# Edge sums beside a sort: marks and resets given separately, features turned one group sooner, rows copied one tick later

**Trace summary.** The page is one execution under the profiler, slowest core; times in us unless marked ns, Lnnn a source line. Parts: engine busy times, 40 slices in busy tenths (PEclk is TensorE's granted clock), DMA queues, the critical chain, the costliest instruction groups (busy, mean ns, idle before and its releaser), DMA issues. The chain is left out here.

```text
span 5609.3 us, 58135 instructions
## 1 busy us (share of the span) xinstructions
PE 3471.0 (62%) x12138; PEld 1998.7 (36%) x12138; DVE 3724.3 (66%) x4203; ACT 1750.8 (31%) x3281; POOL 3543.1 (63%) x3662
## 2 busy tenths in 40 slices
PE   3556668784555555555555543777777777777750
PEld 2334445533333333333333322444444444444430
DVE  9988987753333333333333343988888888888865
ACT  1233334472111111112111211444444444444430
POOL 5440005246777777777777767777777777777762
PEclk8566667795666666666666665777777777777765
DMA  8675658743444444444444422444444444444430
GB/s 198 216 189 199 198 144 246 216 36 94 118 119 118 118 118 119 118 118 118 120 117 118 118 59 63 105 103 104 103 104 103 104 103 104 103 103 104 104 70 20
DMA packets 1375894, 678.01 MB, mean 121 GB/s; under 512 B 1051502, under 2 KB 1254896, under 8 KB 1374836
## 3 DMA queue, kind: packets, MB, share of 16 engines
q1 hardware_dynamic: 1099526, 341.45, 26.1%
q0 software_dynamic: 116880, 124.33, 11.9%
q10 hardware_dynamic: 159390, 211.24, 10.8%
HBM read 344.06 MB, written 332.55 MB: 121 GB/s over the span
## 5 line engine op out<-in xcount | busy, mean ns | idle before, releaser
L1491 POOL DMA_INDIRECT got<-tabg,ix x1568 | 1481.7, 945 | 487.2 <-issue 477.4
L1685 POOL DMA_INDIRECT got<-tabg,ix x1568 | 1482.0, 945 | 477.6 <-issue 477.6
L1589 DVE TENSOR_TENSOR_SCAN own<-mk,own,p_first 128x512 f32<-128x512 bf16 x195 | 248.8, 1276 | 1006.2 <-PE p_first L170 1001.8
L1511 PE MATMUL p_inter<-hid,W 128*128 128x512 f32 x392 | 393.0, 1105 | 568.0 <-DVE run L1597 568.0
L177 PE MATMUL p_out<-ident,run 128*128 128x128 f32 (+1 forms) x3136 | 678.2, 366 | 72.7 <-DVE run L492 52.0
L177 PEld LDWEIGHTS p_out<-ident,run 128*128 128x128 f32 (+1 forms) x3136 | 563.7, 218 | 431.5 <-issue 361.5
L163 PE MATMUL p_got<-ident,got 128*128 128x128 f32 (+1 forms) x784 | 179.4, 370 | 493.8 <-DMA got<-tabg,ix 493.1
L1543 ACT ACTIVATE gate<-p_gate,BF 128x512 f32<-128x512 f32 x196 | 134.7, 687 | 989.3 <-PE p_gate L1513 984.6
L492 DVE TENSOR_TENSOR_SCAN run<-p_mk,run,feat 128x512 f32<-128x512 f32 x302 | 370.3, 1267 | 35.4 <-ACT feat L600 28.0
L607 ACT ACTIVATE rows<-p_out 128x512 f32<-128x512 f32 x392 | 228.7, 597 | 522.6 <-PE p_out L177 495.0
L1819 DVE TENSOR_TENSOR_SCAN top<-p_reset,top,logit 128x512 f32<-128x512 f32 x195 | 248.4, 1274 | 182.3 <-ACT logit L1794 181.9
(11 more groups left out here) (343 smaller groups left out, 6921.2 us busy)
## 6 DMA issues: line engine op xcount, KB each, us to landing
t<-rows ACTq DMA_DIRECT2D x195, 512.0 KB
first<-start SPq DMA_DIRECT2D x780, 128.0 KB
t<-rows ACTq DMA_DIRECT2D x195, 288.0 KB
got<-tabg,ix POOLq DMA_INDIRECT x3136
start<-zeros SPq DMA_DIRECT2D x100, 500.0 KB
ea<-in_ea_dram SPq DMA_DIRECT2D x390, 128.0 KB
mk<-marks SPq DMA_DIRECT2D x780, 64.0 KB, 2.7
start<-zeros SPq DMA_DIRECT2D x195, 256.0 KB
```

Source lines behind the costliest of these rows:

```text
L1491: nc.gpsimd.indirect_dma_start(got[s][0:g.p, cc, h, :], None, tabg, bass.IndirectOffsetOnAxis(ap=ix[0:g.p, g.n, h, cc:cc + 1], axis=0)).th ...
L1511: nc.tensor.matmul(p_inter[s][:, 0:g.w], W2[:, :], hid[s][:, 0:g.w], start=True, stop=True).then_inc(mixed, 1)
L1589: nc.vector.tensor_tensor_scan(own[s][:, 0:g.w], mk[m][:, 0:g.w], p_first[s][:, 0:g.w], prime[:, 0:1] if g.zero else own[1 - s][:, W - 1:W ...
L1685: nc.gpsimd.indirect_dma_start(got[s][0:g.p, cc, h, :], None, tabg, bass.IndirectOffsetOnAxis(ap=ix[0:g.p, g.n, h, cc:cc + 1], axis=0)).th ...
```

**Timings so far.**

| | before |
|---|---|
| time, median of 3 runs | 5613.73 us (5606.17 to 5618.64) |
| the profiled execution: own time, span | 5610.99 us, 5609.3 us |
| busy over the span: PE, DVE, ACT, POOL | 3471.0 (62%), 3724.3 (66%), 1750.8 (31%), 3543.1 (63%) us |
| the scans of L492, 58.7 to 1107.6 us | x302 + x88 + x2, about 1.26 us each |
| VectorE busy, 58 to 813 us (beside and just after the sort) | 701 of 755 us |
| VectorE busy, 813 to 1109 us (after it) | 229 of 296 us |

**Task.**

```python
E, D = 200000, 64                       # edges, features; edges sorted by col
col = edge_index[1]
agg_sum = jax.ops.segment_sum(edge_attr, col, num_segments=n)
agg_max = jax.ops.segment_max(edge_attr, col, num_segments=n)
cnt = jax.ops.segment_sum(jnp.ones((E, 1)), col, num_segments=n)
agg_max = jnp.where(cnt > 0, agg_max, 0.0)
agg_mean = agg_sum / jnp.maximum(cnt, 1.0)
h = jnp.concatenate([x, agg_sum, agg_max, agg_mean, u[batch]], axis=1)
...
```

**Patch.** Features are turned at lag 0 as before, but all else of a group comes a tick later: marks and resets at lag 1, the turns back at lag 2, in the order mark, sums back, reset, maxima back. The marks of a group wait for the sum scan of the group before, its resets for the maximum scan; each has a semaphore, which VectorE waits on before its own scan. The input loads wait on the resets (`floored`). The alternation of banks after the sort is gone: one pair throughout. Before a turn of the keys at tick t, TensorE and ScalarE now go through tick t+1. ScalarE copies rows at lag 2. The last wait of the last turn is dropped with the banks.

```diff
--- before.py
+++ after.py
@@ -395,7 +395,6 @@
     beside = scans_beside(steps)
     ticks_of_turns = [beside[i] for i in turns_at]
     SORTED = max(n for n in beside if n is not None) + 1
-    ALONE = ticks_of_turns[-1] + 1
     with Stage(nc) as c:
         ka, kb = (sb(c, n, [P, SF]) for n in ("ka", "kb"))
         wn_cleared, wn_in = sem(c, "wn_cleared"), sem(c, "wn_in")
@@ -411,23 +410,22 @@
         step, turned_keys, back, split, sorted_out = (sem(c, n) for n in ("step", "turned_keys", "back", "split", "sorted_out"))
         ea_in = [sem(c, f"ea_in{i}") for i in range(AHEAD)]
         stored = [sem(c, f"stored{i}") for i in range(2)]
-        turned, spread, feats, summed, maxed, rowed, drained = (
-            sem(c, n) for n in ("turned", "spread", "feats", "summed", "maxed", "rowed", "drained"))
-        scanned = (summed, maxed)
-        alone_banks = (p_keys, p_mk) if ALONE % 2 == 0 else (p_mk, p_keys)
+        turned, marked, floored, feats, summed, maxed, rowed, drained = (
+            sem(c, n) for n in ("turned", "marked", "floored", "feats", "summed", "maxed", "rowed", "drained"))
+        scanned, spread = (summed, maxed), (marked, floored)
 
         def keys_at(turn):
 
             return (kb, ka) if turns_at[turn] % 2 == 0 else (ka, kb)
 
-        def between_turns(eng, groups, turn, alone):
+        def between_turns(eng, groups, turn):
 
             a = 0
             for t, at in enumerate(ticks_of_turns):
-                run_ticks(eng, a, at + 1, groups)
+                run_ticks(eng, a, at + 2, groups)
                 turn(t)
-                a = at + 1
-            run_ticks(eng, a, NG + 1 + max(lag for lag, _ in groups), alone)
+                a = at + 2
+            run_ticks(eng, a, NG + 1 + max(lag for lag, _ in groups), groups)
 
         indexed = sem(c, "indexed")
         filled = []
@@ -436,7 +434,7 @@
             def _(sp):
                 def load(g):
                     s, row = g.slot(AHEAD), snapped(sp, g.row)
-                    wait_from(sp, spread, g.n - AHEAD + 1)
+                    wait_from(sp, floored, g.n - AHEAD + 1)
                     for h in range(2):
                         sp.dma_start(ea[s][0:g.p, :, h, :], by_edge(ea64, h, row, g.w)).then_inc(ea_in[s], 16)
                     sp.dma_start(mk[s][:, :, 0:g.w], marks[0][:, :, ds(row, g.w)]).then_inc(ea_in[s], 16)
@@ -481,15 +479,14 @@
             def _(dve):
                 def scan(g):
                     s = g.slot(2)
-                    dve.wait_ge(spread, g.n + 1)
                     dve.wait_ge(feats, g.n + 1)
                     wait_from(dve, rowed, 2 * g.n - 2)
-                    banks = alone_banks[g.n % 2] if g.n >= ALONE else p_mk
                     for kind, (op0, op1, initial) in enumerate(((ALU.mult, ALU.add, 0.0), (ALU.add, ALU.max, NEG))):
+                        dve.wait_ge(spread[kind], g.n + 1)
                         if not g.zero:
                             dve.wait_ge(scanned[kind], g.n)
                             initial = run[kind][1 - s][:, W - 1:W]
-                        nc.vector.tensor_tensor_scan(run[kind][s][:, 0:g.w], banks[kind][:, 0:g.w], feat[s][:, 0:g.w],
+                        nc.vector.tensor_tensor_scan(run[kind][s][:, 0:g.w], p_mk[kind][:, 0:g.w], feat[s][:, 0:g.w],
                                                      initial, op0, op1).then_inc(scanned[kind], 1)
 
                 blank.clear()
@@ -558,26 +555,26 @@
                     wait_from(pe, feats, g.n - 1)
                     turn_to_features(nc, p_in[g.slot(2)], ea[s], g, ident).then_inc(turned, 1)
 
-                def spread_marks(g, banks):
-                    for kind in range(2):
-                        mm = nc.tensor.matmul(banks[kind][:, 0:g.w], sel2[:, :], mk[g.slot(AHEAD)][:, kind, 0:g.w], start=True, stop=True)
-                    mm.then_inc(spread, 1)
-
-                def spread_and_turn(g):
-                    turn_group(g)
-                    wait_from(pe, maxed, g.n)
-                    spread_marks(g, p_mk)
-
-                def spread_and_turn_alone(g):
-                    turn_group(g)
-                    pe.wait_ge(maxed, g.n - 1)
-                    spread_marks(g, alone_banks[g.slot(2)])
-
-                def turn_back(g):
-                    for kind in range(2):
-                        pe.wait_ge(scanned[kind], g.n + 1)
-                        wait_from(pe, drained, 2 * g.n + kind - 1)
-                        turn_to_edges(nc, p_out[kind], run[kind][g.slot(2)], g, ident).then_inc(rowed, 1)
+                def spread_kind(g, kind):
+                    wait_from(pe, scanned[kind], g.n)
+                    nc.tensor.matmul(p_mk[kind][:, 0:g.w], sel2[:, :], mk[g.slot(AHEAD)][:, kind, 0:g.w], start=True, stop=True).then_inc(spread[kind], 1)
+
+                def kind_back(g, kind):
+                    pe.wait_ge(scanned[kind], g.n + 1)
+                    wait_from(pe, drained, 2 * g.n + kind - 1)
+                    turn_to_edges(nc, p_out[kind], run[kind][g.slot(2)], g, ident).then_inc(rowed, 1)
+
+                def spread_marks(g):
+                    spread_kind(g, 0)
+
+                def spread_resets(g):
+                    spread_kind(g, 1)
+
+                def sums_back(g):
+                    kind_back(g, 0)
+
+                def maxima_back(g):
+                    kind_back(g, 1)
 
                 def turn_keys(t):
                     pe.wait_ge(step, TURNS[t])
@@ -587,10 +584,8 @@
                         for j in range(4 * q, 4 * q + 4):
                             mm = nc.tensor.transpose(p_keys[q % 2][:, j % 4 * P:(j % 4 + 1) * P], now[:, j * P:(j + 1) * P], ident[:, :])
                         mm.then_inc(turned_keys, 1)
-                    if t == len(turns_at) - 1:
-                        pe.wait_ge(back, 4 * len(turns_at))
-
-                between_turns(pe, [(0, spread_and_turn), (1, turn_back)], turn_keys, [(0, spread_and_turn_alone), (1, turn_back)])
+
+                between_turns(pe, [(0, turn_group), (1, spread_marks), (2, sums_back), (1, spread_resets), (2, maxima_back)], turn_keys)
 
             @block.scalar
             def _(act):
@@ -615,8 +610,7 @@
                         act.wait_ge(turned_keys, 4 * t + q + 1)
                         nc.scalar.activation(then[:, q * 512:(q + 1) * 512], p_keys[q % 2][:, :], ACT.Copy).then_inc(back, 1)
 
-                steps_of_groups = [(0, to_order), (1, to_rows)]
-                between_turns(act, steps_of_groups, keys_back, steps_of_groups)
+                between_turns(act, [(0, to_order), (2, to_rows)], keys_back)
                 for s in range(2):
                     act.wait_ge(stored[s], 16 * ((NG + 2 - s) // 2))
```

**Forecast.** VectorE was taken to bound the part beside the sort, and VectorE or TensorE, by the clock, the part after it. Terms: -12 us beside the sort and -5 us net after it, -17 us, giving 5597 us, range 5580 to 5610.

**After the run.** About level: a run takes 0.36% more time than it did.

The changed kernel took 5630.61 us (median of 25 runs) against 5609.99 us (26 runs) for the kernel before: a ratio of 1.0036, interval 1.0022 to 1.005, so slower by about 0.4%. Its runs also spread more: 5603 to 5661 us, against 5596 to 5619 us before. The profiled run is one of the slowest (5660.43 us, span 5658.7 us). It shows the slower part plainly, but it has more loss than the median run: 49 us between the two profiled runs, 21 us between the medians. No run near the median of the changed kernel was profiled.

A forecast was written before the change was run, and what follows sets the result against it.

The forecast's parts named there:

- The time after the block starts from a barrier and doesn't change: Only the edge-sum block, the first 1109 us, can change; what follows starts from a barrier and stays.
- Beside the sort the marks come sooner, worth 12 us: Beside the sort, at the turns: keys start about 1.5 us sooner; seven first turns give 10 us, second turns perhaps 2.
- two more changes between marks and transposes cost 0.1 us in each group at half clock: After the sort at half clock, TensorE the bound: two more changes per group, estimated at 0.1 us, cost 2 to 3 us.
- 40 groups at full clock gain 8 us: After the sort, features ready a group sooner cut VectorE's idle: 40 groups times 0.5 us, 20 us at best, 8 taken.
- The way to a slower time: After the sort, TensorE longer at half clock: 40 groups at 4.0, not 3.0 us, lose 40 us; 5641 us; slower: 0.08.

**Why the prediction was wrong.**

The prediction was 5597 us, faster; the measured time was 5631 us, slower by 0.36%. The main cause is TensorE's order after the sort. A mark, four transposes of sums, a reset and four transposes of maxima now alternate. In that order TensorE, which bounds this part at the half clock, needs 0.31 us more for each group (4.04 against 3.73 us from one group to the next), and in the profiled run it never had the full clock after the sort: the granted clock between 850 and 1090 us was 0.74 before and 0.50 after. With only the reset put back behind the mark, all else of the change kept, the kernel took 5606 us; with that order alone put into the kernel before, it took 5626 us, against 5608 us for the kernel before in both comparisons.

- **The time after the block starts from a barrier and doesn't change: right.** 48.2 of the 49.4 us between the two profiled runs had arisen by the next stage's first work.
- **Beside the sort the marks come sooner, worth 12 us: right in mechanism, too large.** The sort ended 7.0 us sooner. The scans' waits there fell from 11.1 to 0.8 us. But the waits for the turned keys rose, from 38.2 to 40.1 us before the sort's steps and by another 1.6 us before one small operation. So a pair of turns gained about 1 us (7.0 / 7), not 1.5 us and more, and at the turn read out in both traces it was 0.6 us: about a third of what the scans no longer waited was waited for the keys. The granted clock was also lower between 58 and 813 us (0.58 against 0.65); whether that took part of the gain wasn't isolated. With the reset put back behind the mark the sort ended only 2.9 us sooner, so the interleaved order was worth some 4 us beside the sort in the profiled runs, and it is the cause of the loss after it. No run has it interleaved beside the sort and paired after it.
- **After the sort, two more changes between marks and transposes cost 0.1 us in each group at half clock, 2 to 3 us in all: this term was too small by a factor of three.** They cost 0.31 us. Some 40 of the 80 groups had been at half clock before; over those that is about 13 us.
- **After the sort, 40 groups at full clock gain 8 us, since their features are ready sooner: this step failed.** It took for granted that they would still be at full clock. In the profiled run none of them was: 40 groups at 4.04 instead of 3.0 us are 42 us lost. With the 13 us this makes 55 us, and the trace shows 55.1 us. Nor did the 8 us appear where the clock was kept: with the reset put back behind the mark, clock 0.74 as before, the part after the sort took 303.2 us, against 303.4 us.
- **At the median the split between the two terms isn't shown.** The sort's 7 us and the 21 us lost make about 28 us lost after it, an estimate from the medians and one trace. About 13 us of it would be the longer rhythm, and the rest groups that fell to the half clock. In the kernel before with the interleaved order alone, profiled at 5622 us, the part after the sort took 15.8 us more with 42 of 80 groups at half clock, where there had been 38; there the longer rhythm is nearly all of it.
- **The way to a slower time was named, and held to be unlikely.** The prediction priced it at 40 groups going at 4.0 instead of 3.0 us, 5641 us, with a chance of 0.08 for slower. That 4.0 us agrees with the 4.04 us by luck: it was the average of a window of the kernel before that holds a gap, whose own rhythm at half clock was 3.73 us. And it looked for the reason in other gaps, where it was the order. What was missing is that the clock after the sort was already divided between 0.5 and 1.0 before the change (0.74 on average from 850 to 1090 us), so that any new order there could move the balance.
- **The single pair of banks wasn't the loss.** After the sort the scans now wait for marks (1.33 us per group at half clock) where they had waited for features. Only the name changed: at the half clock TensorE works nearly without a gap in both, and the wait is for its rhythm. With the second pair put back the kernel still took 5627 us, and with the order undone and one pair of banks it took 5606 us.

The forecast was also counted from 5614 us, the median of 3 runs; 26 runs gave 5610 us.

That the loss is there only while the clock is at half is shown by two runs that add work. With the four feature transposes of each group given twice, in the same interleaved order, the clock was 0.91 from 850 to 1090 us and the kernel took 5596 us; with the four transposes of the sums given twice, 0.91 and 5606 us. With marks and resets given twice instead, the clock stayed at 0.50 and the kernel took 5739 us.

What remains open is what about a rhythm lets the clock rise. Within the interleaved order more transposes raised it and more marks didn't. A long unbroken run of transposes isn't needed, since transposes added in a place where the run stayed short raised it as well. Nor do more marks hold it down in every order: with marks and resets paired and given twice, the clock was 0.77 and the kernel took 5618 us. That the changed kernel's scatter comes from the clock's level is likely but not shown: only one of its runs was profiled.

The Trainium skill, page "TensorE: Matmul & The Clock Gate", section "What's actually happening", says that the clock goes to 2.4 GHz after a busy stretch and falls back after an idle one. By that rule, with busy read as in the profile, the changed kernel should have been at full clock after the sort. Its trace shows TensorE busy 48.00 of 48 us and 36.00 of 36 us at 0.50, so a share of busy time read this way doesn't tell the clock here, and the measurement decides.

**What to carry to other kernels.**

Where a part is bound by TensorE and the clock line of the profile shows both levels in it, work out the sum at each level, and give the mix of levels a chance of its own; a wide spread of run times may be a sign that the mix differs from run to run. Keep matmuls of one kind together where they can be: splitting a pair cost 0.31 us in a group of 3.73 us here at the half clock, though each half could then start sooner. And a wait that changes its name (from features to marks) without a new gap on the engine behind it need be no new cause.

**What the runs showed of the hardware.**

TensorE can stay at the half clock through a long stretch in which it hardly pauses: in the changed kernel's profiled run the clock was 0.50 from 813 to 1109 us, with TensorE busy 235.68 of the 240 us from 850 to 1090. Work that it doesn't need can shorten the time: 784 extra transposes took the changed kernel from 5631 to 5596 us, below the 5606 us of the kernel before on the same chip. And the kernel whose profiled run stayed at one level after the sort was far more regular: four runs within 0.7 us with the marks given twice, against 58 us between the fastest and slowest of 25 of the changed kernel. The profile's clock figure wants a check against the length of like matmuls: with the marks given twice it reads 1.00 from 100 to 200 us, though a feature transpose took 417 ns there, as it did at 0.50 after the sort.
